# The spread pass behind the gate and up passes in the expert chunks of L0

### Which function is being tuned?

```python
x = x + 0.5 * _L0_ffn_ref(_layernorm(x, axis=-1), ...)   # before and after the L0 attention

# _L0_ffn_ref: 16 experts of 64 hidden units, two per token, and a shared expert of 352 units
shared = silu(x @ shared_w_gate.T) * (x @ shared_w_up.T) @ shared_w_down.T
shared = shared * sigmoid(x @ shared_gate_w.T)
rw, sel = top_k(softmax(x @ gate_w.T), 2)
rw = rw / rw.sum(axis=-1, keepdims=True)
combine = zeros((N, 16)).at[arange(N)[:, None], sel].set(rw)
g, h = split(einsum('nd,edf->nef', x, w_gate_up), 2, axis=-1)
h = silu(g) * h
out = einsum('nef,efd,ne->nd', h, w_down, combine) + shared
```

### What was edited?

In each iteration `k` of the L0 expert stages PE takes the six gate and up passes of chunk `k + 2` first and the spread pass of chunk `k + 1` after them. No pass, bank, wait or transfer is added or taken away, and the other engines' programs are the same.

```diff
                 for k in range(N0):
+                    if k + 2 < N0 + last:
+                        up0(m, r, p, k + 2)
                     if k + 1 < N0:
                         spread0(m, r, p, k + 1)
-                    if k + 2 < N0 + last:
-                        up0(m, r, p, k + 2)
                     if k + 1 == N0 and last:
                         spread0(m, r, p, N0)
                     if k:
                         down0(r, p, k - 1)
```

### Where does the old version spend its time?

One profiled execution on the slowest core, in us unless ns is written; L12 is line 12 of the kernel. 1 busy time (PEld: TensorE's weight loads), 2 busy tenths in 40 slices (PEclk: granted clock), 3 DMA queues, 4 the chain that ended last, 5 costly groups with the idle time before them and its releaser, 6 DMA issues.

```text
span 1176.7 us, 17000 instructions
## 1 busy us (share of the span) xinstructions
PE 985.9 (84%) x4796; PEld 786.1 (67%) x4796; DVE 813.2 (69%) x2536; ACT 649.1 (55%) x1287; POOL 644.5 (55%) x599
## 2 busy tenths in 40 slices
PE   4999999988889999997665499997289963999980
PEld 3888888866668888886444488776157753877760
DVE  6777787757777777776544477776389834777774
ACT  4666665677645555554110367666278712767663
POOL 1666666633336666665577266667116763566661
PEclk9999999999999999999555699999599956999995
DMA  9960000000000000000011676762311116676637
GB/s 327 412 279 1 0 0 0 1 1 0 2 1 1 1 0 0 0 0 1 28 49 54 214 251 235 245 228 83 114 36 34 47 42 218 214 249 235 241 104 227
DMA packets 44918, 122.79 MB, mean 104 GB/s; under 512 B 8240, under 2 KB 21168, under 8 KB 38960
## 3 DMA queue, kind: packets, MB, share of 16 engines
q1 hardware_dynamic: 34864, 101.24, 24.0%
q0 software_dynamic: 9984, 20.73, 5.6%
HBM read 31.25 MB, written 42.27 MB: 62 GB/s over the span
## 4 chain that ended last, share of the span: by engine, by line
PE 47%; POOL 18%; DVE 11%; issue 10%; DMA 10%; ACT 4%; DVEq 0%; POOLq 0%; SPq 0%; ACTq 0%
PE bank L807 12%; PE bank L803 11%; PE bank L804 11%; POOL slot_rows L497 10%; DMA y_rows<-ysb,to_row 7%; POOL y_rows L517 6%; PE bank L811 4%; PE bank L868 3%; DVE lo L1813 2%; POOL rstd L439 2%; PE bank L1054 1%; DVE work L1488 1%; DMA y_pairs<-y_rows 1%; PE bank L824 1%; DVE ysb L1782 1%
## 5 line engine op out<-in xcount | busy, mean ns | idle before, releaser
L464 POOL TENSOR_TENSOR lo<-work,hi 128x512 fp32r<-128x512 f32 (+1 forms) x176 | 227.4, 1292 | 171.3 <-ACT hi L603 171.2
L517 POOL DMA_INDIRECT y_rows<-ysb,to_row x184 | 194.1, 1055 | 144.6 <-DVE ysb L1782 92.2
L603 ACT ACTIVATE hi<-work 128x512 fp32r<-128x512 f32 (+1 forms) x176 | 111.0, 631 | 101.3 <-DVE work L1439 100.8
L1429 DVE TENSOR_TENSOR work<-work,bank 128x512 f32<-128x512 f32 (+1 forms) x176 | 120.4, 684 | 53.7 <-ACT work L609 47.3
L497 POOL DMA_INDIRECT slot_rows<-row,pos x128 | 125.2, 978 | 50.0 <-issue 35.7
L803 PE MATMUL bank<-xh,w_high 128*128 128x512 f32 (+1 forms) x352 | 141.2, 401 | 2.3 <-ACT work L609 1.6
L1813 DVE TENSOR_TENSOR lo<-work,hi 128x512 fp32r<-128x512 f32 x184 | 127.0, 693 | 17.7 <-ACT hi L678 14.3
L807 PE MATMUL bank<-xl,w_high 128*128 128x512 f32 (+1 forms) x352 | 139.1, 395 | 0.0
L804 PE MATMUL bank<-xh,w_low 128*128 128x512 f32 (+1 forms) x352 | 138.9, 395 | 0.0
L676 ACT ACTIVATE work<-bank,staged 128x512 f32<-128x512 f32 x184 | 129.6, 706 | 6.4 <-PE bank L807 6.1
L1439 DVE TENSOR_TENSOR work<-work,bank 128x512 f32<-128x512 f32 (+1 forms) x176 | 120.4, 684 | 12.8 <-DVE work L1429 2.1
(11 more groups left out here) (222 smaller groups left out, 2300.8 us busy)
## 6 DMA issues: line engine op xcount, KB each, us to landing
staged<-experts SPq DMA_DIRECT2D x46, 1028.0 KB, 5.0
slot_rows<-row SPq DMA_DIRECT2D x1, 19008.0 KB, 51.4
xg<-slot_rows SPq DMA_DIRECT2D x46, 264.0 KB, 3.9
y_pairs<-y_rows SPq DMA_DIRECT2D x16, 512.0 KB, 5.1
experts_raw<-w_all SPq DMA_DIRECT2D x2, 2048.0 KB, 14.1
y_rows<-ysb,to_row POOLq DMA_INDIRECT x184
w_raw<-w_all SPq DMA_DIRECT2D x4, 520.0 KB, 7.5
slot_rows<-row,pos POOLq DMA_INDIRECT x128, 2.3
```

The costliest lines, as they stand in the source:

```text
L464: nc.gpsimd.tensor_tensor(lo[0:M, n, :], work[0:M, 1, n, :], hi[0:M, n, :].bitcast(F32), ALU.subtract).then_inc(s_ul, 1)
L517: nc.gpsimd.indirect_dma_start(y_rows[:], bass.IndirectOffsetOnAxis(to_row[:, t % 4, b:b + 1], 0), ysb[:, t % 2, b, :], None).then_inc(m_s ...
L603: A(hi[0:M, n, :], work[0:M, 1, n, :], ACT.Copy).then_inc(s_uh, 1)
L1429: V.tensor_tensor(S, S, UP[(p + k) % 2][0:M, :], ALU.mult).then_inc(s_t, 1)
```

### What were the times without the change?

| what | before |
|---|---|
| time, median of 3 runs (lowest to highest) | 1183.1 us (1180.87 to 1188.4) |
| the profiled execution: time / span | 1178.5 us / 1176.7 us |
| granted TensorE clock, mean over the span | 0.905 |
| PE busy | 985.9 us (84%) |
| DVE busy | 813.2 us (69%) |
| ACT busy | 649.1 us (55%) |
| POOL busy | 644.5 us (55%) |

### What happened to the run time?

Run time stayed within half a per cent, up by 0.34%.

| what | before | after |
|---|---|---|
| time, median of 20 runs each | 1182.74 us | 1186.32 us |
| lowest to highest | 1177.57 to 1189.55 us | 1182.47 to 1191.46 us |
| ratio of after to before, 95% interval | | 1.0034 [1.0019, 1.0049] |
| span of the profiled execution | 1176.7 us | 1183.3 us |
| granted TensorE clock, mean over that span | 0.905 | 0.900 |

The change makes the kernel slower by 3.6 us (1186.32 - 1182.74; by the interval 2.2 to 5.8 us): inside the predicted range, a third of a per cent, and measurable.

What follows compares the result with a forecast made beforehand. PE was taken to bound the L0 expert stages; at most 3 us of tight spots against 1.2 us of vanishing waits summed to 0 to 2 us, giving 1183.5 us, range 1177 to 1191 us.

Steps and rivals of the forecast that it cites:

- PE sets the pace, and its sum of passes stays: L0 expert stages: PE busy throughout both windows, passes unchanged in number and length; time moves only by PE's waits.
- DVE is held up by the late spread pass, but PE doesn't feel it: L0 groups: spread pass 1.40 us later delays DVE's product by about 0.4 us in one chunk, without reaching PE.
- DVE's idle time further on: Same chunk: DVE idles 0.52 us soon after, waiting for POOL; PE takes that chunk's down product two iterations later.
- The early gate and up passes cost some tenths of a us per group: L0 groups: six passes come 0.22 us earlier, inputs ready about then; tight spots cost at most 3 us in 16 groups.
- 0 to 2 us: Whole kernel: net of PE's gained and lost waits, a change that can't be told from the spread of the runs.
- 1.2 us of waits before the spread pass that would go away: L0 expert stages: PE's waits ahead of the spread pass, 1.2 us in all, disappear as a gain.
- The strongest rival of the prediction: Routing chunks: DVE lacks slack, PE pays 1.40 us per group, 16 x 1.40 = 22 us, 1205 us; slower by over 1%: 0.06.

Runs made afterwards that it cites:

- 8 short passes: Against the kernel before: one extra 128-column matrix pass ahead of chunk 5's up passes in iteration 3 of odd groups, 8 in all; ratio 1.0024 [1.0005, 1.0044].
- the changed kernel once more: The changed kernel run again with no edit, for a second trace; ratio to the kernel before 1.0043 [1.0025, 1.0061], median 1186.90 us.

### Why was the prediction right, and what it mis-sized?

**The main cause.** The change made the kernel slower by 3.6 us (2.2 to 5.8), and the traces of the two L0 expert stages show about 2.4 us of it as waits of PE: 1.2 us in the steady groups, 1.0 us of it in their iteration 3, 0.8 us at the end of the first stage, and 0.3 and 0.2 us at the starts of the first and the second. In iteration 3 of each group, where PE makes the gate and up products of chunk 5, it now comes to those passes 0.23 us earlier, by the spread pass that used to lie in front of them, and the banks that they overwrite are not free yet. ACT, in the order of its program, waits 0.69 us for POOL and then spends 1.65 us on the next group's normalization in the chunk before (L581, four instructions), and its Silu of chunk 3 follows directly; so that Silu and with it DVE's first product of chunk 3 are late there. (No run moved this work of ACT; that it is what makes them late is read from the timeline.) Before, the up pass began 0.26 to 0.34 us after that product's end in the twelve groups in question; after, it begins 0.13 to 0.17 us after it, with its weight load standing idle for that product in all twelve. Iteration 3 takes 2.35 us instead of 2.27 us and a group 27.15 us instead of 27.05 us, 1.2 us over the twelve groups (the rest is iteration 1, 0.02 us longer, whose cause no run shows). With the old order put back in iteration 3 alone a group took 27.07 us and the ratio to the kernel before, both times on one chip, fell from 1.0043 [1.0025, 1.0061] to 1.0010 [0.9991, 1.0028]; with the new order in iteration 3 alone a group took 27.14 us. So the moved pass had acted as a cushion in front of tight waits, and its loss, not the lateness of the pass itself, is what costs the groups their time.

**PE sets the pace, and its sum of passes stays: right.** The windows (120 to 236 us and 380 to 470 us) show PE busy throughout, and outside iteration 3 the mean lengths of the iterations agree to 0.03 us before and after; the largest difference is those 0.02 us in iteration 1. But the windows leave out the last passes of the first stage and both starts; the second stage begins at about 338 us and not at 380 us. PE does wait there, and three of the losses below lie there.

**DVE is held up by the late spread pass, but PE doesn't feel it: right in the groups, wrong at the end of the first stage.** The forecast let DVE's idle time further on absorb the delay. DVE waited for the spread pass for 15.1 us in all instead of 0.6 us. With the old order in iteration 3 alone it still waited for 14.5 us, and the groups took 27.07 us: next to none of that reached PE there. The forecast followed one group, and that one has a next. In the last group of the first stage DVE also prepares the attention's norms, in the first chunks, and before the change it caught up afterwards by running ahead of PE. Held at each spread pass it can't, and then PE runs out of other passes. DVE lines of that group, first the kernel before, then after, each with the last pass of the stage (columns: start us, us, engine, line, operation, tiles [idle before <- releaser]):

```profile
224.72 0.69 DVE L1439 TENSOR_TENSOR work<-work,bank 128x512 f32<-128x512 f32 x1
...
229.13 0.69 DVE L1439 TENSOR_TENSOR work<-work,bank 128x512 f32<-128x512 f32 x1
...
236.14 0.68 DVE L1439 TENSOR_TENSOR work<-work,bank 96x512 f32<-96x512 f32 x1 [0.47 <-DVE work L1429]
...
238.90 0.50 PE L807 MATMUL bank<-lo,w_high 96*128 96x512 f32 x1 [0.62 <-POOL lo L464]
```

```profile
226.87 0.69 DVE L1439 TENSOR_TENSOR work<-work,bank 128x512 f32<-128x512 f32 x1 [0.98 <-PE bank L868]
...
231.43 0.69 DVE L1439 TENSOR_TENSOR work<-work,bank 128x512 f32<-128x512 f32 x1 [1.01 <-PE bank L868]
...
237.62 0.68 DVE L1439 TENSOR_TENSOR work<-work,bank 96x512 f32<-96x512 f32 x1 [0.47 <-issue]
...
240.37 0.49 PE L807 MATMUL bank<-lo,w_high 96*128 96x512 f32 x1 [0.34 <-POOL lo L464]
```

The lines are DVE's second products of chunks 5, 7 and 10. DVE waits 0.5 to 1.0 us for the spread pass in each of five chunks, its last product is 1.48 us later, and the stage's last pass 1.47 us. The group began 0.67 us late, so 0.8 us of it is the group's own (22.39 to 23.18 us). With the new order in the last groups alone it took 23.17 us, with the old order in them alone 22.37 us. In the last group of the second stage DVE has no norms to prepare, and the group took 21.86 us in all of these.

**The early gate and up passes cost some tenths of a us per group: right in kind, and their size was 0.1 us.** The bound was at most 3 us over both stages, and the waits measured 1.2 us. What failed is the sum of "0 to 2 us", no change to be told from the spread: it set that loss against 1.2 us of waits before the spread pass that would go away, and had no term for the last group of the first stage. The waits went away and nothing was gained: they lay at the start of the second stage, where PE now waits for DVE at the up pass instead, once for 0.65 us, and the stretch from the stage's first spread pass to its first low pass grew from 5.00 us (343.15 - 338.15) to 5.24 us (346.71 - 341.47). The start of the first stage has the same loss and no term in the forecast either. There PE waits for the first Silu results in any order; before, the spread pass was made ahead of that wait, now it comes after it, and the wait is longer by as much. First the kernel before, then after (columns as above):

```profile
24.82 0.80 PE L803 MATMUL bank<-xh,w_high 128*128 128x512 f32 x1 [1.57 <-ACT work L609]
```

```profile
24.70 0.74 PE L803 MATMUL bank<-xh,w_high 128*128 128x512 f32 x1 [1.85 <-ACT work L609]
```

From the first spread pass to the first low pass it took 7.33 to 7.38 us in three traces with the old order there and 7.64 and 7.65 us in two with the new, all with the clock at its lower level for 3.4 us of it. In the other four the clock was there for 6.8 us, and it took 8.00 us in the old order and 8.24 to 8.84 us in the new.

That the time fell into the range all the same says little for the sum: the range (1177 to 1191 us) would have held a loss of 8 us.

**The granted clock was not in the sum.** In the trace of the changed kernel the stages themselves account for 1.3 us (209.02 to 210.34), 0.6 us (208.97 to 209.53) and the starts for 0.3 and 0.2 us, 2.4 us together, at the low end of the measured 2.2 to 5.8 us. Two stretches behind the stages also grew in that trace, where the clock was lower. Windows from the end of the second stage to the first send of rows by POOL, in the kernel before and in the changed one, then in the old order with 8 short passes (columns: stretch, us, busy PE, PEld, DVE, ACT, POOL; clock, DMA share, GB/s):

```profile
552.12:570.54 18.42, 10.10 (x35) 5.48 (x35) 10.81 (x64) 3.79 (x6) 3.05 (x4) 0.64 0.00 0
```

```profile
556.24:576.11 19.87, 11.56 (x35) 6.90 (x35) 10.81 (x64) 3.79 (x6) 3.05 (x3) 0.52 0.00 0
```

```profile
552.92:572.79 19.87, 11.55 (x35) 6.89 (x35) 10.82 (x64) 3.79 (x6) 3.05 (x4) 0.52 0.00 0
```

DVE, ACT and POOL do the same work in all three. Before, the clock fell 1.6 us after the stage's last pass, rose 10.2 us later for 3.4 us, and fell again; in the other two it fell 1.0 us after the last pass and didn't rise, which costs 19.87 - 18.42 = 1.45 us in this stretch. Of the nine traces four show the spell at full clock (18.3 to 18.5 us) and five don't (19.4 to 19.9 us). They don't divide by the order of the passes: the changed kernel's second trace has the spell, and the old order with 8 short passes doesn't. They do divide by when the clock first fell: 1.5 to 1.8 us after the stage's last pass in the four with the spell, 1.0 us (four traces) or 2.3 us (one) in those without. Why, no run shows. In attention the changed kernel's trace had the clock at 0.57, for the most part at the lower of its two levels (0.50, 1.2 GHz), in one stretch of 4 us that the kernel before ran at 1.00 (2.4 GHz),

```profile
248.00:252.00 4.00, 4.00 (x27) 3.33 (x27) 1.15 (x2) 2.20 (x6) 0.31 (x2) 1.00 0.02 4
```

```profile
249.50:253.50 4.00, 4.00 (x14) 2.72 (x13) 0.69 (x1) 0.97 (x3) 0.28 (x2) 0.57 0.02 4
```

and three of nine traces took about 2 us longer between the stages for such drops (106.2 to 106.3 us against 104.2 to 104.6 us): both of the changed kernel and that with the old order in iteration 3, but not that with the spread pass between gate and up there, which ends the first stage as late.

The Trainium skill (TensorE: Matmul & The Clock Gate, What's actually happening) says that the gate's timing is free-running and doesn't start over with the kernel, so that the place of a transition varies from run to run. The traces agree: in the two traces of the changed kernel the clock fell 1.0 and 1.8 us after the second stage's last pass, in all nine 1.0 to 2.3 us.

The clock is not all that differs from trace to trace. From the first to the last low pass of the down product L1's two expert stages, which the change doesn't touch, took 143.8 to 148.1 us and 145.5 to 149.8 us in the nine traces, in the kernel before 148.05 and 146.39 us and in the changed one 143.79 and 149.20 us. That is more than the whole effect, and of either sign.

**What stays open.** Kernels that keep the loss in iteration 3 were 1.8 to 5 us slower than the kernel before by their ratios, more by the middle values than the 1.2 to 2.4 us that their traces show by waits in the stages. For two of them the interval doesn't reach down to what the trace shows: the changed kernel once more was 3.0 to 7.2 us slower (2.4 us in the trace), and with the old order in the last groups alone it was 2.8 to 6.9 us (1.5 us). With the new order in iteration 3 alone the interval, up to 3.7 us, holds the trace's 1.2 us and no change as well. So part of the time lost probably isn't such waits, and what it is wasn't shown. A lengthening of 1.0 us by 8 short passes in the old order cost 2.8 us (0.6 to 5.2), which would fit a kernel whose later stages lose clock when the expert stages end later. The mean granted clock of the runs leans that way without deciding it: 0.9007 before against 0.8995 in the changed kernel once more, and 0.9008 against 0.8995 with the 8 short passes (each mean known to about 0.0004); but it was 0.9002 with the old order in the last groups alone, which was as slow as the change. The strongest rival of the prediction, 1.40 us lost in each group and 1205 us, is out: the groups lost 0.1 us each.

### What carries over to other kernels?

In an engine that works through its program in order, a pass that waits for little also keeps the passes behind it from arriving too early; before it is moved, compare how long after the release of its bank each of the following passes starts now (here 0.26 to 0.34 us, of which the hand-over itself takes 0.13 to 0.17 us) with the time it is moved by (0.23 us). Look at the last round of a loop by itself: an engine that is held up there has nothing behind which the delay can hide. And a change of 0.1% of a kernel's time (1.2 us here) is told from the starts of its passes in the stage's trace, not from the run times, which spread by 0.4 to 1% here.

### What did the hardware show that I had not expected?

- A wait of under 0.16 us on TensorE doesn't show as idle time between passes, because their shown ends overlap (0.39 us shown, 0.23 us apart). It shows as idle time ahead of the weight load (0.12 to 0.24 us in iteration 3 after the change, 0.04 us where nothing is waited for).
- The first pass after a set of four transposes seems to be shown too early: it begins 0.03 us after the fourth transpose, though the transposes begin 0.11 us after each other, and the next pass begins 0.32 us after it and not 0.23 us. The two together, 0.35 us, are about one transpose and one pass (0.11 + 0.23), so no time is lost there, whatever pass comes first.
- An L0 expert stage repeats to a few hundredths of a us in two executions of one kernel (210.34 and 210.31 us, 209.53 and 209.56 us), while whole executions of it differ by 10 us (1182.01 to 1191.72 us in twelve). L1's expert stages don't repeat: in the same two traces the first took 143.79 and 144.16 us, the second 149.20 and 146.15 us.
